# Expert weights fetched per tile and used as TensorE's stationary side, instead of resident weights and an inner layer that is transposed

### What is the reference?

```python
xf = _layernorm(x)                                   # (6250, 256)
probs = softmax(xf @ gate_w + gate_b)                # 8 experts
top2_vals, top2_idx = jax.lax.top_k(probs, 2)
cw = zeros((N, 8)).at[arange(N)[:, None], top2_idx].add(top2_vals)
...
def step(acc, params):
    w1, bb1, w2, bb2, we = params                    # (256, 512), (512,), (512, 256), (256,)
    h = jax.nn.gelu(xf @ w1 + bb1, approximate=False)
    y = h @ w2 + bb2
    return (acc + we[:, None] * y, None)
...
x = x + ffn(xf)
```

### Which lines change?

The resident `w1`, `w2` and `b1` go. Tile k's weights (512 KB each for `W1` and `W2`, of the expert read from `expert_of`) are fetched from DRAM into rings of four, on the queue that also loads the tiles and `mid`. The up product is written the other way round: blocks of `W1` are the stationary side and the transposed tile moves, so the inner layer comes out transposed, in four blocks of 128 hidden units by 128 slots. The transposes of the inner layer and their copy on VectorE go. The bias is now one value for each partition: it is added within four Gelu instructions on ScalarE, which read PSUM and write `hidt`; VectorE only picks the tile's four bias columns. TensorE's order in a step is transpose of x (k+2), up (k+1), down (k).

```diff
-            fb.w1 = fb.sb("fw1", [P, EXPERTS, 2, HID], F32)
-            fb.w2 = fb.sb("fw2", [P, EXPERTS, HID // P, D], F32)
-            fb.b1 = fb.sb("fb1", [P, EXPERTS, HID], F32)
+            fb.b1_rows = fb.sb("fb1_rows", [EXPERTS * (HID // P), P], F32)
...
-                for e in range(X):
-                    sp.dma_start(fb.w1[:, e, :, :], fw1[e].rearrange("(c p) n -> p c n", p=P)).then_inc(fb.loads, 16)
-                    sp.dma_start(fb.w2[:, e, :, :], fw2[e].rearrange("(c p) n -> p c n", p=P)).then_inc(fb.loads, 16)
-                sp.dma_start(fb.b1[:, :, :], fb1.unsqueeze(0).to_broadcast([P, X, HID])).then_inc(fb.loads, 16)
+                sp.dma_start(fb.b1_rows[:, :], fb1.rearrange("e (c p) -> (e c) p", p=P)).then_inc(fb.loads, 16)
                 sp.dma_start(fb.b2[:, :, :], fb2.unsqueeze(0).to_broadcast([P, X, D])).then_inc(fb.loads, 16)
...
-        hid = b.sb("hid", [P, 2, HID], F32)
+        w1 = b.sb("w1_now", [P, RING, 2, HID], F32)
+        w2 = b.sb("w2_now", [P, RING, HC, D], F32)
+        b1_all = b.sb("b1_columns", [P, EXPERTS, HC], F32)
+        b1_now = b.sb("b1_now", [P, RING, HC], F32)
         hidt = b.sb("hidt", [P, 2, HID], F32)
         ye = b.sb("ye", [P, 2, D], F32)
...
-                def load(k, j, pair):
+                def load_rows(k, way, turn):
+                    j = way % 2
+                    e = sp.value_load(fb.expert_of[0:1, bass.ds(k, 1)], min_val=0, max_val=EXPERTS - 1)
                     if not early(k):
                         sp.wait_ge(x_turned, k - 1)
                         sp.wait_ge(home_ready, k - 1)
                     sp.dma_start(xe[:, j, :], kp.sent[bass.ds(k * P, P), :]).then_inc(x_in[j], 16)
-
-                def load_both(t, j, pair):
-                    load(t, j, pair)
-                    sp.dma_start(kp.acc[:, t, 0:D], kp.mid[bass.ds(t * P, P), :]).then_inc(mid_in, 16)
-
-                steps(sp, NT, load_both)
-                load(NT, NT % 2, NT // 2)
-                with sp.Fori((NT + 1) // 2, T // 2) as pair:
-                    for j in range(2):
-                        load(pair * 2 + j, j, pair)
+                    if not number(k) or k >= RING:
+                        sp.wait_ge(gelu_ready, (k - RING + 1) * HC)
+                    sp.dma_start(w1[:, way, :, :], fw1[bass.ds(e, 1)].rearrange("o (c p) n -> p (o c) n", p=P)
+                                 ).then_inc(w1_in[way], 16)
+                    if not number(k) or k >= RING:
+                        sp.wait_ge(down_done, k - RING + 1)
+                    sp.dma_start(w2[:, way, :, :], fw2[bass.ds(e, 1)].rearrange("o (c p) n -> p (o c) n", p=P)
+                                 ).then_inc(w2_in[way], 16)
+
+                def load(k, way, turn):
+                    load_rows(k, way, turn)
+                    if number(k) and k < 2:
+                        return
+                    if number(k) and k - 2 >= NT:
+                        return
+                    sp.dma_start(kp.acc[:, k - 2, 0:D], kp.mid[bass.ds((k - 2) * P, P), :]).then_inc(mid_in, 16)
+
+                for k in range(4):
+                    load(k, k, 0)
+                with sp.Fori(1, (NT + 2) // RING) as turn:
+                    for way in range(RING):
+                        load(turn * RING + way, way, turn)
+                for k in range((NT + 2) // RING * RING, (NT + 2) // RING * RING + RING):
+                    load(k, k % RING, k // RING)
+                with sp.Fori((NT + 2) // RING + 1, T // RING) as turn:
+                    for way in range(RING):
+                        load_rows(turn * RING + way, way, turn)
+                for k in range(T // RING * RING, T):
+                    load_rows(k, k % RING, k // RING)
...
-                def expert(k):
-                    return pe.value_load(fb.expert_of[0:1, bass.ds(k, 1)], min_val=0, max_val=EXPERTS - 1)
-
                 def turn_x(k, j, pair):
                     pe.wait_ge(x_in[j], (pair + 1) * 16)
                     if not early(k):
@@ -1648,71 +1666,58 @@
                                                    kp.ident[:, :])
                     last.then_inc(x_turned, 1)
 
-                def up(k, j, pair):
+                def up(k, way, turn):
+                    j = way % 2
+                    pe.wait_ge(w1_in[way], (turn + 1) * 16)
                     pe.wait_ge(xet_ready, k + 1)
                     if not early(k):
-                        pe.wait_ge(hid_ready, k - 1)
-                    e = expert(k)
-                    for c in range(2):
-                        last = nc.tensor.matmul(kp.bank[2 + j][:, :], xet[:, j, c * P:(c + 1) * P], fb.w1[:, e, c, :],
-                                                start=(c == 0), stop=(c == 1))
+                        pe.wait_ge(gelu_ready, (k - 1) * HC)
+                    for h in range(HC):
+                        for c in range(2):
+                            last = nc.tensor.matmul(kp.bank[2 + j][:, h * P:(h + 1) * P],
+                                                    w1[:, way, c, h * P:(h + 1) * P], xet[:, j, c * P:(c + 1) * P],
+                                                    start=(c == 0), stop=(c == 1))
                     last.then_inc(up_done, 1)
 
-                def turn_h(k, j, pair):
-                    pe.wait_ge(gelu_ready, k + 1)
-                    if not early(k):
-                        pe.wait_ge(hidt_ready, k - 1)
-                    for c in range(HC):
-                        last = nc.tensor.transpose(kp.bank[4 + j][:, c * P:(c + 1) * P], hid[:, j, c * P:(c + 1) * P],
-                                                   kp.ident[:, :])
-                    last.then_inc(h_turned, 1)
-
-                def down(k, j, pair):
-                    pe.wait_ge(hidt_ready, k + 1)
+                def down(k, way, turn):
+                    j = way % 2
+                    pe.wait_ge(w2_in[way], (turn + 1) * 16)
                     if not early(k):
                         pe.wait_ge(y_ready, k - 1)
-                    e = expert(k)
-                    for c in range(HC):
-                        last = nc.tensor.matmul(kp.bank[6 + j][:, 0:D], hidt[:, j, c * P:(c + 1) * P],
-                                                fb.w2[:, e, c, :], start=(c == 0), stop=(c == HC - 1))
+                    for h in range(HC):
+                        pe.wait_ge(gelu_ready, k * HC + h + 1)
+                        last = nc.tensor.matmul(kp.bank[6 + j][:, 0:D], hidt[:, j, h * P:(h + 1) * P],
+                                                w2[:, way, h, :], start=(h == 0), stop=(h == HC - 1))
                     last.then_inc(down_done, 1)
 
-                pe.wait_ge(fb.loads, 16 * (2 * EXPERTS + 2))
+                pe.wait_ge(fb.loads, 16 * 2)
+                nc.tensor.transpose(kp.bank[4][:, 0:EXPERTS * HC], fb.b1_rows[:, :],
+                                    kp.ident[0:EXPERTS * HC, 0:EXPERTS * HC]).then_inc(bias_turned, 1)
                 turn_x(0, 0, 0)
                 turn_x(1, 1, 0)
                 up(0, 0, 0)
 
-
-                def step(k, j, pair):
+                def step(k, way, turn):
+                    j = way % 2
+                    if not number(k) or k + 2 < T:
+                        turn_x(k + 2, j, turn * 2 + way // 2 + 1)
                     if not number(k) or k + 1 < T:
-                        up(k + 1, 1 - j, pair + j)
-                    if not number(k) or k + 2 < T:
-                        turn_x(k + 2, j, pair + 1)
-                    turn_h(k, j, pair)
-                    if not number(k) or k >= 1:
-                        down(k - 1, 1 - j, pair - 1 + j)
-
-                steps(pe, T, step, peeled=2)
-                down(T - 1, 1, T // 2 - 1)
+                        up(k + 1, (way + 1) % RING, turn + (way + 1) // RING)
+                    down(k, way, turn)
+
+                steps(pe, T, step, RING)
...
-                def bias_h(k, j):
+                def pick_bias(k, way):
+
                     e = expert(k)
-                    dve.wait_ge(up_done, k + 1)
-                    if not early(k):
-                        dve.wait_ge(h_turned, k - 1)
-                    nc.vector.tensor_tensor(hid[:, j, :], kp.bank[2 + j][:, :], fb.b1[:, e, :], ALU.add
-                                            ).then_inc(hid_ready, 1)
-
-                def copy_h(k, j):
-                    dve.wait_ge(h_turned, k + 1)
-                    if not early(k):
-                        dve.wait_ge(down_done, k - 1)
-                    nc.vector.tensor_copy(hidt[:, j, :], kp.bank[4 + j][:, :]).then_inc(hidt_ready, 1)
+                    if not number(k) or k >= RING:
+                        dve.wait_ge(gelu_ready, (k - RING + 1) * HC)
+                    nc.vector.tensor_copy(b1_now[:, way, :], b1_all[:, e, :]).then_inc(bias_ready, 1)
 
                 def bias_y(k, j, pair):
                     e = expert(k)
@@ -1735,21 +1740,20 @@
                 dve.wait_ge(spare_ready, 1)
```

(54 more changed lines are left out.)

### What does the profiler show before the change?

The page is one execution under the profiler, slowest core; times in us unless marked ns, Lnnn a source line. Parts: engine busy times, 40 slices in busy tenths (PEclk is TensorE's granted clock), DMA queues, the critical chain, the costliest instruction groups (busy, mean ns, idle before and its releaser), DMA issues. The chain is left out here.

```text
span 4992.6 us, 75065 instructions
## 1 busy us (share of the span) xinstructions
PE 3596.2 (72%) x12543; PEld 2221.7 (44%) x12544; DVE 3416.2 (68%) x8867; ACT 1631.9 (33%) x3599; POOL 3337.4 (67%) x3577
## 2 busy tenths in 40 slices
PE   6377777777777777756777777777777777219993
PEld 4244444444444444433444444444444444117772
DVE  7577777777777777766777777777777777304444
ACT  3233333333333333322333333333333343002222
POOL 4577777777777777747777777777777777352223
PEclk8677877777778787777777677777777777559996
DMA  4355555555555555535555555555555555423225
GB/s 141 101 138 139 139 142 138 140 138 140 138 140 138 141 140 140 138 81 144 144 146 143 146 144 145 146 145 144 145 144 145 146 143 145 146 85 97 75 65 174
DMA packets 321284, 670.43 MB, mean 134 GB/s; under 512 B 76854, under 2 KB 152772, under 8 KB 320937
## 3 DMA queue, kind: packets, MB, share of 16 engines
q0 software_dynamic: 170848, 469.37, 35.9%
q1 hardware_dynamic: 148585, 199.90, 14.3%
q10 hardware_dynamic: 1792, 0.53, 0.0%
HBM read 602.38 MB, written 75.12 MB: 136 GB/s over the span
## 5 line engine op out<-in xcount | busy, mean ns | idle before, releaser
L981 POOL DMA_INDIRECT rows<-table,idx x3232 | 3056.7, 946 | 1025.9 <-issue 940.7
L1128 PE MATMUL bank<-rows,hit 128*128 128x260 f32 (+1 forms) x6464 | 2642.2, 550 | 931.2 <-DVE acc L1236 913.4
L1128 PEld LDWEIGHTS bank<-rows,hit 128*128 128x128 f32 x6464 | 1447.6, 254 | 1876.8 <-DVE acc L1236 1568.6
L1236 DVE TENSOR_TENSOR acc<-acc,bank 128x260 f32 (+1 forms) x3232 | 1353.1, 419 | 138.6 <-issue 27.0
L1223 DVE TENSOR_TENSOR rows<-rows,bank 128x1024 f32<-128x1024 f32 x808 | 945.8, 1211 | 16.6 <-ACT rows L1014 16.6
L1011 ACT ACTIVATE arg<-arg 128x32 f32<-128x32 f32 (+1 forms) x404 | 88.4, 219 | 2484.1 <-DVE arg L1216 2484.1
L1209 DVE TENSOR_TENSOR arg<-rows,bank 128x32 f32<-128x32 f32 (+1 forms) x404 | 71.4, 177 | 899.7 <-DMA rows<-table,idx 899.7
L1190 DVE TENSOR_TENSOR hit<-bank,dst_loc 128x256 f32<-128x256 f32 x1616 | 670.5, 416 | 0.0
L1117 PE MATMUL bank<-du,hit_t 128*128 x3232 | 378.4, 183 | 140.4 <-ACT hit_t L1005 80.9
L1005 ACT ACTIVATE hit_t<-gap,ones 128x1024 bf16<-128x1024 bf16 x404 | 463.8, 1148 | 20.2
L1000 ACT ACTIVATE gap<-loc,minus_node 128x1024 bf16<-128x1024 bf16 x404 | 462.7, 1145 | 11.6 <-DMA loc<-loc_row 11.4
(11 more groups left out here) (216 smaller groups left out, 2139.7 us busy)
## 6 DMA issues: line engine op xcount, KB each, us to landing
loc<-loc_row SPq DMA_DIRECT2D x404, 256.0 KB, 3.7
rows<-table,idx POOLq DMA_INDIRECT x3232
sent<-zeros SPq DMA_DIRECT2D x202, 68.3 KB
xe<-sent SPq DMA_DIRECT2D x106, 128.5 KB, 2.1
got<-back SPq DMA_DIRECT2D x96, 128.0 KB, 3.4
fw<-in_L_ffn_W SPq DMA_DIRECT2D x16, 512.0 KB, 9.0
table<-acc POOLq DMA_DIRECT2D x49, 130.0 KB
table<-acc SPq DMA_DIRECT2D x49, 128.5 KB, 3.8
```

What stands on the lines that cost most here:

```text
L981: pool.indirect_dma_start(rows[:, way, n, 0:R], None, table, bass.IndirectOffsetOnAxis(idx[:, way, n:n + 1], 0)).then_inc(rows_in[way], 16)
L1128: nc.tensor.matmul(sum_bank[n % 4][:, 0:R], hit[:, way, n, :], rows[:, way, n, 0:R], start=True, stop=True).then_inc(summed, 1)
L1236: nc.vector.tensor_tensor(kp.acc[:, t, 0:R], kp.acc[:, t, 0:R], sum_bank[n % 4][:, 0:R], ALU.add).then_inc(added, 1)
```

### What were the times without the change?

| | before |
|---|---|
| time, median of 3 runs | 4997.88 us (4997.43 to 5000.2) |
| profiled execution: time, span | 4994.34 us, 4992.6 us |
| mean granted TensorE clock | 0.759 |
| TensorE busy | 3596.2 us (72%) |
| VectorE busy | 3416.2 us (68%) |
| GpSimd busy | 3337.4 us (67%) |
| ScalarE busy | 1631.9 us (33%) |
| HBM read, written | 602.38 MB, 75.12 MB |
| first load of a tile in the expert phase | at 4467.2 us |
| TensorE's first and last instruction on weights there | 4471.3 us, 4908.4 us |

### What did the forecast say?

TensorE was taken to bound the expert phase before the change. Savings of 7 us (49 tiles) and 20 us (57 tiles), less 4 us at the start, plus 2 us at the end, gave about 25 us less: 4973 us, range 4945 to 5030.

### Faster or slower?

The edit hardly moved the run time (+0.34%).

The changed kernel takes 5014.54 us (median of 9 runs, 5005.95 to 5018.66) against 4997.88 us (9 runs, 4994.51 to 5000.2). The ratio is 1.0034, with a 95% interval of 1.0023 to 1.0044: slower by 17 us. From the first load of a tile to the first load of the last phase the profiled executions show 465.8 us (4468.1 to 4933.9) against 454.5 us (4467.2 to 4921.8), so 11 of the 14.5 us between the two spans lie in the expert phase.

What follows compares the result with a forecast made beforehand.

Steps and rivals of the forecast that it cites:

- TensorE's gain: Expert phase: without the four inner transposes, TensorE needs about 3.7 us a tile instead of 4.10 us.
- The DMA engines' throughput: Expert phase: weights at 391 to 426 GB/s plus other traffic need 3.85 us a tile for 49 tiles, then 3.5 us.
- DMA needs 3.85 us a tile: First 49 tiles, while `mid` is loaded: 2.7 us for 1 MB of weights plus 1.15 us of other traffic.
- some friction: Allowance on the tile times: 49 tiles at 3.95 us save 7 us, 57 at 3.75 us save 20 us.
- The strongest way to slower: Weight fetches sharing the tiles' queue reach only 300 GB/s beside scatters: 4.5 us a tile, about 5040 us; slower overall 0.24.
- The landing of the tiles: Rival in the follow-ups: tiles landing late behind 1 MB of weights bind; deepening their buffer alone saves 20 to 30 us.
- The start of the phase: Start of the expert phase: the first weights are now waited for, giving about 4 us back.
- The shorter pipeline: End of the expert phase: the shorter pipeline saves 2 us.

### Why was the forecast wrong, and what it had right?

The forecast was 4973 us, 25 us less than before, with a range from 4945 to 5030 us. The time was 5014.54 us: inside the range, but 0.34% slower, where faster was given 62% and slower 24%.

**Main cause.** The 1 MB of weights fetched for each tile doubles the time in which the scattered outputs land (2.5 to 5.3 us; 2.7 us with the fetch left out), and the two buffers that a scatter reads, the outputs two deep and the destinations four deep, cannot cover that. VectorE writes the destinations of tile k+2, then adds the bias of tile k; GpSimd scatters tile k; when that has landed VectorE may write the destinations of tile k+4. This loop takes 8.7 us for two tiles where TensorE would need 7.5. Its part without the landing is 3.2 us, so, as an estimate, it holds TensorE up once a scatter takes more than 4.3 us to land. This is shown by making only the outputs' buffer four deep and the destinations' eight deep: all weights are still fetched, and the kernel takes 4962.97 us, 29 us less than the kernel before beside it (4992.35 us), instead of 17 us more.

**TensorE's gain: right.** It was put at 3.7 us a tile instead of 4.10 us, from the end of the four transposes and from weight loads that a 128-column stream just covers. With the fetch left out the step was 3.74 us a tile and the kernel took 36 us less than before (4956.11 against 4992.44 us). The step fell by 0.36 us: the transposes had held TensorE for 0.44 us from their start to that of the next product, and the up product in sixteen short streams takes 1.95 us instead of 1.88. Sixteen loads took 1.86 us, 0.11 us apart ((1.86 - 0.19) / 15, with 0.19 us for one).

**The DMA engines' throughput: about right in size, wrong as the only price.** The forecast took the 391 GB/s of the resident weights' stream plus the share of the other traffic and came to 3.85 us a tile while `mid` is loaded. With outputs and destinations deeper 130 activations, five a tile, fall into 100 us: 26 tiles, 3.85 us each, at 364 GB/s. Behind that, TensorE's 3.74 us rule again, against 3.5 us forecast for DMA. If these are the engines' limit, the term is small: about 0.11 us for 49 tiles, 5 us, of the 7 us between that kernel and the one without fetches. That it is their limit was not tested: the rate is about the same (370 GB/s) when the tiles' buffer is deeper as well, but with outputs and destinations alone deeper TensorE's short waits there are for landed tiles, and SyncE still waits about 1 us a tile for a free place in the ring of `W2`.

**The step that failed** is the one from bytes to time: "DMA needs 3.85 us a tile", with "some friction" (0.1 us over that while `mid` is loaded, 0.05 us over TensorE's 3.7 us behind it), treated the fetch as a flow alone and put the longer landings of the other transfers at nothing. A tile then took 4.31 us from 4600 to 4700 us, where 3.95 us were forecast, and 4.00 instead of 3.75 us from 4700 to 4800 us. The trace of before had the numbers: a scatter landed after 2.5 us, and VectorE asked for it 3.26 us after its start, so about 0.8 us of the 4.10 us of a tile was to spare. The landing became 2.8 us longer. Without that wait the rest of the sum held: with outputs and destinations deeper the kernel took 29 us less than before, against 25 us forecast.

**The strongest way to slower, as named, was a limit of 300 GB/s** with 4.5 us a tile and 5040 us. The figure was near what the changed kernel shows (331 GB/s, 4.31 us), but the cause is the other way round: the low rate is what the loop leaves, not what holds it. With the buffers of tiles, outputs and destinations all deeper the same engines moved 370 GB/s. With `W2` resident and only `W1` fetched the DMA share was 0.67, the rate 212 GB/s, and the kernel took 4990.33 us, no better than before within its noise; there the same loop takes 8.13 us for two tiles, and tiles follow each other at 4.07 us.

**The landing of the tiles was a rival, and it fell.** TensorE's visible wait in the changed kernel is for tiles (4.0 us to land). With that buffer alone four deep and loaded earlier, the waits for tiles went and the time stayed 13 us over before (5005.47 against 4992.35 us): VectorE's wait for scatters remained, 166.7 us in 360 us.

**The start of the phase** (4 us) was about right: the first up product began at 4475.2 us instead of 4471.3 us, 3 us later when counted from the first load of a tile. **The shorter pipeline** (2 us at the end) was about right too: with the fetch left out TensorE took 397.8 us from the first up product to the end of the last down product instead of 437.4 us, 1.4 us less than 106 steps of 0.36 us explain.

On sharing, the Trainium skill ("DMA: Bandwidth & Descriptors", section "Issuing engines are not separate DMA queues") says that transfers started by different engines run on the same 16 DMA engines and interleave. The traces agree: the scatters have a queue of their own, filled by GpSimd, and landed after 4.4 us (`W1` alone) and 5.3 us (both) instead of 2.5 us once SyncE's queue carried weights.

What stays open: whether the outputs' buffer or the destinations' alone would do was not tried, nor a swap of VectorE's order (bias before destination). The code lets one estimate it. With only the outputs deeper, the destination of tile k+4 would still ask for the scatter of tile k, and the loop would stay at 8.7 us. With only the destinations deeper, the bias of tile k+2 would ask for it, in a loop of bias, scatter and landing of 1.28 and 5.5 us, 6.8 us for two tiles, under TensorE's 7.5. So the destinations are likely to be the buffer that mattered. Why a scatter already lands after 4.4 us when the engines are only two thirds busy was not measured either. The fetch put into the kernel before, without the new layout, cost 37 us where 10 to 20 were expected; the same waits are seen there, but their sum was not taken apart.

### What carries over to other kernels?

Before adding traffic, list every loop that passes through a transfer (buffer filled, sent, landed, freed), divide its length by the number of tiles that pass before it closes, and compare with the period; do it again with landings twice as long. That number is the buffer's depth less the tiles by which it is filled ahead: the destinations here are four deep, but written two tiles ahead, which leaves two. If the traffic is needed, deepen in the same change the buffers whose loops no longer fit: here that turned 17 us lost into 29 us gained, while a deeper buffer for the tiles alone left the kernel 13 us slower than before. A wait seen on the busy engine may be two steps behind the wait that causes it; follow it back to the engine that waits for a landing.

### What did the runs show of the hardware that was not expected?

A DMA share near 1 is no proof that throughput binds: the share was 0.99 at 331 GB/s in the changed kernel and 1.05 to 1.07 at 364 to 370 GB/s with more buffers and the same transfers for each tile. Where TensorE was the limit again (from 4700 us on, 3.7 us a tile) the share was still 1.03 and 1.04, at 351 and 352 GB/s. The resident weights of the kernel before had streamed at 391 to 426 GB/s.

With W1 alone fetched, tiles on the same queue as the weights still landed after 2.0 us, while scatters on the other queue went from 2.5 to 4.4 us. So a queue shared with the bulk was not what made a transfer late. When each is issued against the bulk may be, but no run tests it.

In float32, weight loads followed each other every 0.11 us at full clock under 128-column streams, so splitting one product into four blocks of stationary weights cost only 0.07 us (1.95 us for 16 records against 1.88 us for 4).
